# Normalising 96 channels ahead of a convolution and 96 beside it, with band loads, bias loads and filler matmuls moved or cut

## The diff under test

Five things are edited together. (1) Each normalising operation of the front writes channels 0 to 95 only; GpSimd then writes channels 96 to 191 of all 32 columns, and `to_columns(6)` waits for it. (2) All four bands of unit 0 are issued by SyncE as soon as the table of taps is in DRAM, without waiting for x to land; the weights come after them. ScalarE's six bands of units 1 to 3 are issued one by one at steps j = 8 to 15 instead of two at each of j = 1 to 4. (3) The bias and gain loads go from ScalarE's queue, early, to SyncE's queue behind the bands of unit 3. (4) Unit 3 gets its fourth band by DMA instead of a GpSimd copy. (5) Fillers: 44 to 36 at the start, 24 to 8 between the lower and the upper turns, and the 3 in each of steps 8 to 15 are dropped.

```diff
-EARLY = 1
+EARLY = {8: (1, 0), 9: (1, 1), 11: (2, 0), 12: (2, 1), 14: (3, 0), 15: (3, 1)}
+CN = C // 2
-COPIED = (3, 5, 7, 9, 11)
+COPIED = (5, 7, 9, 11)
-BUSY_START, BUSY_WAIT, BUSY_TURN = 44, 24, 3
+BUSY_START, BUSY_WAIT = 36, 8
...
# SyncE
-            sp.wait_ge(ld_x[1], 16 * B)
+            sp.wait_ge(st_ker, 32)
+            sp.wait_ge(blank[0], 1)
+            for i in range(CG):
+                band(0, i)
             # the four weight loads
-            sp.wait_ge(st_ker, 32)
-            for k in range(NU):
+            for k in range(1, NU):
...
+                if k == SLOTS - 1:
+                    # the five bias and gain loads, ahead of this on ScalarE's queue
...
# GpSimd
                 for w in NORM_POOL[q]:
-                    last = pool.tensor_scalar(XN[:, w, :], X[:, w, :], VR[:, w:w + 1], SM[:, w:w + 1], ALU.mult, ALU.add)
+                    last = pool.tensor_scalar(XN[:, w, 0:CN], X[:, w, 0:CN], VR[:, w:w + 1], SM[:, w:w + 1], ALU.mult, ALU.add)
                 last.then_inc(xnP, 1)
+            for w in range(W):
+                last = pool.tensor_scalar(XN[:, w, CN:C], X[:, w, CN:C], VR[:, w:w + 1], SM[:, w:w + 1], ALU.mult, ALU.add)
+            last.then_inc(xnP, 1)
...
# ScalarE: normal() writes 0:CN; in the steps j
-                if j == EARLY:
+                if j in EARLY:
+                    k, c = EARLY[j]
                     act.wait_ge(st_ker, 32)
-                if EARLY <= j < EARLY + SLOTS:
-                    act.wait_ge(blank[j - EARLY], 1)
-                    upper_bands(j - EARLY)
+                    act.wait_ge(blank[k], 1)
+                    upper_band(k, c)
...
# VectorE: normal() writes 0:CN
# TensorE
             for j in range(8, W // 2):
                 pe.wait_ge(ev_x, j - 7)
-                keep_busy(j % 8, ident, P, BUSY_TURN, 2 * C)
...
+                if k == CN // UC:
+                    pe.wait_ge(xnP, STATS + 1)
```

More of the change, by code:

```diff
@@ L271, in _, with band @@
                 sp.dma_start(NATU[:, b * HP:b * HP + H, :], x[b, P:C].rearrange("c (h w) -> c h w", h=H)).then_inc(ld_x[1], 16)
+            def band(k, i):
+                c = i % PC
+                landed = ld_first if k in COPIED and i == 0 else ld_band
+                sp.dma_start(BAND[k % SLOTS][i * W:(i + 1) * W, c, 0:RUN], band_source(k, c)).then_inc(landed[k % SLOTS], 16)
             f1 = w1[0:GROUPS * 3 * RP1, :].rearrange("(g p r) c -> p g (r c)", g=GROUPS, r=3)
             f2 = w2[0:GROUPS * RP2, :].rearrange("(g p) f -> p g f", g=GROUPS)
-            sp.wait_ge(ld_x[1], 16 * B)
+            sp.wait_ge(st_ker, 32)
+            sp.wait_ge(blank[0], 1)
+            for i in range(CG):
+                band(0, i)
             for rp in (slice(0, RP1 // 16 * 16), slice(RP1 // 16 * 16, RP1)):
@@ L285, in _ @@
                     sp.wait_ge(conv, 2 * (k - SLOTS + 1))
-                for c in range(PC):
-                    landed = ld_first if k in COPIED and c == 0 else ld_band
-                    sp.dma_start(BAND[k % SLOTS][c * W:(c + 1) * W, c, 0:RUN], band_source(k, c)).then_inc(landed[k % SLOTS], 16)
+                for i in range(PC):
+                    band(k, i)
+                if k == SLOTS - 1:
+                    sp.dma_start(b1s[:, :], b1.rearrange("(m p) -> p m", p=P), allow_slow_non_contiguous=True).then_inc(ld_b, 16)
+                    sp.dma_start(b2s[:, 0:1], b2[0:P].rearrange("(p o) -> p o", o=1)).then_inc(ld_b, 16)
+                    for e in range(2):
+                        sp.dma_start(b2s[e * C1:(e + 1) * C1, 1:2], b2[P:C].rearrange("(p o) -> p o", o=1)).then_inc(ld_b, 16)
+                    sp.dma_start(gains[:, :], gain).then_inc(ld_b, 16)
             for b in range(B):
@@ L390, in _ @@
             act.activation(tab[:, 0:1], eps[:, 0:1], ACT.Sqrt).then_inc(warm, 1)
[L391 to L395, removed]
             act.wait_ge(ker_step, 9)
@@ L429, in normal @@
                         deviation(q + 1)
-                    last = act.activation(XN[:, w, :], X[:, w, :], ACT.Identity, bias=SM[:, w:w + 1], scale=VR[:, w:w + 1])
+                    last = act.activation(XN[:, w, 0:CN], X[:, w, 0:CN], ACT.Identity, bias=SM[:, w:w + 1], scale=VR[:, w:w + 1])
                 last.then_inc(xnA, 1)
@@ L444, in _ @@
                     w = NORM_ACT[0][j - (W // 2 - 1 - BETWEEN)]
-                    act.activation(XN[:, w, :], X[:, w, :], ACT.Identity, bias=SM[:, w:w + 1], scale=VR[:, w:w + 1])
+                    act.activation(XN[:, w, 0:CN], X[:, w, 0:CN], ACT.Identity, bias=SM[:, w:w + 1], scale=VR[:, w:w + 1])
             for q in range(STATS):
@@ L656, in normal @@
                     if w not in NORM_ACT[q] and w not in NORM_POOL[q]:
-                        v.tensor_scalar(XN[:, w, :], X[:, w, :], VR[:, w:w + 1], SM[:, w:w + 1], ALU.mult, ALU.add).then_inc(xnV, 1)
+                        v.tensor_scalar(XN[:, w, 0:CN], X[:, w, 0:CN], VR[:, w:w + 1], SM[:, w:w + 1], ALU.mult, ALU.add).then_inc(xnV, 1)
             for q in range(STATS):
```

## What the kernel has to compute

```python
# x: (16, 192, 32, 32) float32; W1: (768, 192); W2: (192, 768)
w_sym = (w + rot90(w, 1) + rot90(w, 2) + rot90(w, 3)) * 0.25
x = x + depthwise_conv7x7(layernorm_over_channels(x, eps=1e-6), w_sym)   # padding 3
t = tokens(x)                                     # (16, 1024, 192)
t = t + bitlinear(gelu(bitlinear(layernorm(t, eps=1e-5), W1, b1)), W2, b2)
out = from_tokens(t)
# bitlinear: 5 groups of output rows, sign(W - mean) each; then 5 groups of images,
# y * 128 / (max|y| of the group + eps), clipped
```

## Baseline

| what | us |
|---|---|
| time before, median of 3 runs (lowest to highest) | 178.7 (178.39 to 178.7) |
| the profiled execution's own time | 178.68 |
| its span on the slowest core (core 5) | 176.9 |
| spans of the other cores | 174.3 to 176.0 |
| TensorE matmul busy, core 5 | 146.2 (83%) |
| VectorE busy, core 5 | 136.9 (77%) |
| ScalarE busy, core 5 | 117.7 (67%) |
| GpSimd busy, core 5 | 58.4 (33%) |
| mean granted TensorE clock, die 0 and die 1 | 0.962 and 0.945 |

### One profiled run, no edit

One profiled execution on the slowest core, in us unless ns is written; L12 is line 12 of the kernel. 1 busy time (PEld: TensorE's weight loads), 2 busy tenths in 40 slices (PEclk: granted clock), 3 DMA queues, 4 the chain that ended last, 5 costly groups with the idle time before them and its releaser, 6 DMA issues.

```text
span 176.9 us, 3942 instructions; the slowest of 8 cores (174.3 to 176.9 us)
## 1 busy us (share of the span) xinstructions
PE 146.2 (83%) x1584; PEld 115.6 (65%) x1584; DVE 136.9 (77%) x311; ACT 117.7 (67%) x194; POOL 58.4 (33%) x82
## 2 busy tenths in 40 slices
PE   0267994969999999997889999999989999999300
PEld 0257973859999999997667576646446666666200
DVE  6570489865768678899999899899499999842891
ACT  3000489948794778694678898989699877722660
POOL 8891038905224527073075980000000000000250
PEclk9996999699999999999999999999999999999955
DMA  4992999995799999800000000000000000000097
GB/s 110 241 187 50 159 164 231 269 257 133 213 221 220 230 218 220 188 5 6 2 0 0 4 0 0 2 4 0 0 0 4 0 0 0 6 0 0 30 288 216
DMA packets 5612, 17.14 MB, mean 97 GB/s; under 512 B 2301, under 2 KB 2621, under 8 KB 5594
## 3 DMA queue, kind: packets, MB, share of 16 engines
q1 hardware_dynamic: 3126, 11.90, 28.8%
q10 hardware_dynamic: 2468, 4.99, 12.3%
HBM read 14.34 MB, written 2.55 MB: 95 GB/s over the span
## 4 chain that ended last, share of the span: by engine, by line
PE 57%; DVE 25%; DMA 7%; ACT 4%; issue 2%; ACTq 1%; POOL 1%; DVEq 1%; SPq 0%
PE psum L974 17%; PE psum L1073 12%; PE psum L1111 12%; DMA area<-x 7%; PE psum L1115 6%; DVE ST L627 2%; PE psum L961 2%; DVE ST L713 2%; DVE SB L735 2%; DVE am L797 2%; PE psum L928 2%; PE psum L1062 2%; DVE xn_words L657 1%; PE psum L1059 1%; DVE XT L911 1%
## 5 line engine op out<-in xcount | busy, mean ns | idle before, releaser
L974 PE MATMUL psum<-area,XT 128*105 128x128 f16 x504 | 30.6, 218 | 0.9 <-DVE XT L682 0.9
L974 PEld LDWEIGHTS psum<-area,XT 128*105 128x105 f16 x504 | 29.4, 126 | 1.2 <-issue 1.0
L530 ACT ACTIVATE area<-psum,b1s 128x768 f32<-128x768 f32 x24 | 21.7, 902 | 4.9 <-PE psum L1073 4.0
L381 POOL TENSOR_TENSOR xn_words<-area,XT 64x512 f32<-64x512 f32 x3 | 3.8, 1281 | 62.8 <-ACT area L585 62.8
L797 DVE TENSOR_REDUCE am<-area 128x1 f32<-128x1536 f32 (+2 forms) x14 | 20.9, 1512 | 1.0 <-ACT area L530 0.9
L564 ACT ACTIVATE area<-area,gm 128x768 f32<-128x768 f32 x24 | 20.5, 927 | 1.5 <-DVE gm L844 1.5
L682 DVE TENSOR_TENSOR XT<-psum,XT 64x384 f16<-64x384 f32 x24 | 13.4, 560 | 10.2 <-ACT XT L453 9.8
L924 PE MATMUL psum<-ident 128*128 128x128 f16 x142 | 12.8, 257 | 10.1 <-POOL ident L301 7.7
L413 ACT ACTIVATE X<-psum 105x384 f32<-105x384 f32 x16 | 7.0, 499 | 17.7 <-PE psum L932 16.8
L453 ACT ACTIVATE XT<-psum 64x384 f16<-64x384 f32 x24 | 11.8, 493 | 9.7 <-PE psum L961 9.1
L924 PEld LDWEIGHTS psum<-ident 128*128 128x128 f16 x142 | 11.0, 119 | 10.8 <-POOL ident L301 7.7
(11 more groups left out here) (157 smaller groups left out, 326.8 us busy)
## 6 DMA issues: line engine op xcount, KB each, us to landing
area<-kz_d SPq DMA_DIRECT2D x18, 244.6 KB, 6.8
area<-kz_d ACTq DMA_DIRECT2D x16, 244.6 KB, 7.7
area<-x SPq DMA_DIRECT2D x3, 512.0 KB, 7.6
late<-kz_d SPq DMA_DIRECT2D x6, 244.6 KB, 8.2
out<-XT SPq DMA_DIRECT2D x2, 512.0 KB, 3.6
area<-x SPq DMA_DIRECT2D x3, 256.0 KB, 10.6
out<-xn_words SPq DMA_DIRECT2D x3, 256.0 KB, 3.3
late<-kz_d ACTq DMA_DIRECT2D x3, 244.6 KB, 7.2
```

Of the source, the lines that this page charges most:

```text
L530: act.activation(Y2[s][:, m], m1p[c % 2], ACT.Identity, bias=b1s[:, m:m + 1], scale=1.0).then_inc(ev1, 1)
L974: last = t.matmul(o, XT[:, k * UG + g, pair, a:a + R], BAND[k % SLOTS][:, :, q * KCH + a * KTAP:q * KCH + a * KTAP + 2 * W], start=(a == 0 ...
```

## On the chip

Run time went up by 0.67%.

The changed kernel is slightly slower: the ratio of its time to that of the kernel before is 1.0067, with a 95% interval of 1.0037 to 1.0098, about 1.2 us on 178.7. (The medians of all 20 runs are 180.41 and 178.7 us; the ratio leaves out runs disturbed on one die, so it is smaller than their quotient.)

What follows compares the result with a forecast made beforehand. The prediction took the front to lie whole on the path, with TensorE the limit from the convolution's start; 0.9 + 0.4 + 1.1 - 0.2 = 2.2 us, from 178.7 to 176.5 us, range 175.2 to 178.0.

Steps and rivals of the forecast that it cites:

- A microsecond gained before it should reach the end.: Front, before the convolution: it lies whole on the path, TensorE limits afterwards, so the gain of 2.2 us reaches the end.
- The fillers between the turns: Front, between the turns on TensorE: 24 fillers took 1.34 us on the chain; 16 fewer give about 0.9 us.
- the shorter last operations: VectorE's last five normalising operations: 2.60 us falls by 1.1 us; fillers ahead of the convolution may take 0.2 us back.
- ScalarE's band issues no longer ahead of the first columns: Steps j of the front: two band issues on ScalarE, 0.87 us, no longer hold back the first columns; gain 0.4 us.
- The early bias loads' effect on x: Loads ahead of the front: moving the bias loads may bring x in a little earlier; nothing counted.
- Unit 0's bands now fill a stretch in which the queues moved only 69 GB/s, so I expect no wait for bands.: Band loads: despite one more DMA for unit 3, unit 0's bands use a thin 69 GB/s stretch; no wait expected.
- GpSimd's added operations: GpSimd's 32 operations: some 12 us, wanted only some 15 us after the convolution starts, so off the path.
- a falling clock that doubles the steps: Turns on TensorE: fewer fillers lower the clock, later steps take twice as long, costing some 3 us; slower 0.09.

## Review

### Why the prediction was wrong

The forecast was 176.5 us, with 84% for faster; the time came out 0.67% above the kernel before (interval 0.37 to 0.98%), on the other side; the median was 180.4 us.

The main cause: the new placing of the band and weight loads, with which the convolution's bands come too late for the earlier start, unit 1's first. (The convolution runs in 12 units; the bands are the banded matrices of a unit, four loads each.) In the changed kernel all four bands of unit 0 and then the weights go ahead of unit 1's two lower bands on SyncE's queue, while ScalarE's queue spends its share of the engines on units 1 to 3. Unit 1's bands landed at 38.1 us in the mean of the cores, for a convolution that started at 32.4 and wants them 3.7 us later, at 36.1. Seven of the eight cores waited for them. The convolution grew from 44.2 to 47.6 us, which is 3.4 of the 3.7 us that the front had gained. The number that shows it: with the old placing of bands and biases, and everything else of the change kept, the kernel took 0.9940 of the time before (0.9893 to 0.9986), with a convolution of 44.1 us; with the new placing of the bands and only the biases put back it took 1.0136 (1.0068 to 1.0204), with one of 47.8 us and a wait ahead of unit 1 on every core. Between these two kernels only the placing of the bands and the weights, queue and time of issue, differs. In the mean of the cores they lie 1.8 us apart (173.7 and 175.5 us); the rest of the 2% is the slowest core.

Point by point:

- "A microsecond gained before it should reach the end." This was the premise, and it holds only while no band has to be waited for. It was read from a chain without such a wait, at a start of 36 us in the mean. It held for the mean of the cores with the old placing of the loads: 2.4 us gained at the start gave 2.5 us at the convolution's end. The time is that of the slowest core, and fell by 1.1 us only.
- The fillers between the turns and the shorter last operations, put at 0.9 + 1.1 less 0.2, together 1.8 us. With the half normalisation, the fewer fillers and unit 3's DMA alone, all other loads as before, the start moved by 2.4 us, so these terms were, if anything, too small; the last operations went from 2.60 to 1.51 us, 1.1 as forecast.
- ScalarE's band issues no longer ahead of the first columns, put at 0.4 us. This belongs to the moves of the loads. With these moves alone the start came 1.4 us earlier, but x had landed 1.1 us earlier in that execution, so some 0.3 us is left.
- The early bias loads' effect on x, counted as nothing. The runs show none beyond the scatter: with only the biases put back early the changed kernel's convolution started at 32.1 us, for 32.4 with them late, while the landing of x varied by up to 1.2 us between executions. The front as a whole was forecast too small (2.2 us, measured 3.7, of which 0.6 us is x landing earlier), and the time came out on the slow side all the same.
- "Unit 0's bands now fill a stretch in which the queues moved only 69 GB/s, so I expect no wait for bands." This is the step that failed. The figure for the stretch, 14.2 to 19.3 us, was that of the slowest core and the lowest of the eight; the cores' mean was 123 GB/s before the change and 155 after it, 0.2 MB a core more. What was issued into it is unit 0, whose bands landed at 22.7 us and were wanted at 32.4, while unit 1's moved from 35.6 to 38.1. By 34 us the cores had moved 6.7 MB each in the mean, for 6.6 before the change: up to there the question was not how many bytes, but whose bands come first and when they are wanted. The waits for DMA came to 2.3 us a core, on the slowest core 3.5.
- GpSimd's added operations, put at some 12 us and off the path: they took 13.1 us and were indeed in time for unit 6. But they push its copies back: with the old copy for unit 3 kept, every core waited 1.9 to 2.8 us for it. The change's DMA for unit 3 is what averts this.
- The rival named for the other side, a falling clock that doubles the steps: the granted clock did fall, to 0.50 from 20 to 25 us on every core (before the change it was that low on three of the eight), yet the start came 3.7 us earlier. With each band load cut to half the kernel ran at 0.9882 of the time before with the turns at such a clock too. A cost of the clock is seen only behind the wait: after 3.5 us of it, units ran partly at 1.2 GHz and gave up about 1.6 us more on the slowest core (2.48 for 1.88 us, then 0.91 for 0.53 and 3.92 for 3.29).

What each part of the new placing costs was not taken apart to the end. Order alone is not all of it. With unit 1's bands moved ahead of the weights its wait vanished and others took its place, of up to 1.1 us ahead of unit 2 on five cores and 1.9 to 2.5 us ahead of unit 4 on six, at 1.0059 of the time before. The bias loads, whose issue held SyncE for 17 us on the slowest core of the changed kernel, do not explain the wait for unit 4: with unit 1 moved ahead SyncE issued unit 4's first band on every core the moment it could, and the unit took 12.5 us to land. It took 11.6 us with the new placing and the biases early, and 8.6 with the old placing. The engines also moved less then: from 34 to 46 us, with 6.7 MB a core moved before that in each of the four, 228 GB/s with the old placing and 189, 193 and 201 with the new (unit 1 ahead; the changed kernel; its biases early). Why the new placing moves less is open, and so is what the small bias packets add; the new placing with unit 1 ahead and the biases early was not run. The slowest core also lies further from the mean than before, 177.9 against 175.3 us over the compared runs, where it was 177.1 against 175.2: in the profiled executions a core whose x comes late starts up to 4.3 us after the first one, for 2.6 before. That the mean of the cores is unchanged and the slowest is 0.8 us later is the form that the 0.67% takes.

### What to carry to other kernels

When a change starts a stage earlier, look up when each of its inputs lands and compare it with the new time at which it is wanted; a chain without a wait for them only says that they were in time for the old start. Put loads on a queue in the order in which they are wanted, keep each unit split over both queues, and let nothing that needs no earlier result stand behind a wait that others need; the first of these alone was not enough here. Read how full a stretch is on all cores, not on the slowest. Before one part of a change is taken away in an experiment, ask which other part leans on it.

### What the runs showed of the hardware

A VectorE operation can stand still for a whole GpSimd instruction. Five operations of 105x192 float32, normally about 0.5 us each, took 5.51 us beside a float16 copy of 32x3914 on GpSimd in the kernel before with every band load cut to half, and the longest of them 3.65 us, the copy's own 3.63. On three more cores of that run one operation took 3.69 to 3.72 us beside a copy of 3.44. The Trainium skill, "SBUF — State Buffer", section "SBUF: two separate sides", has VectorE and GpSimd share one pair of ports that is locked for a whole instruction, for some kinds of VectorE operation; four stalls of about the copy's full length agree.

Small loads can hold their issuer. The load of b2, 0.5 KB in 128 pieces, kept SyncE busy for 8.2 us behind ten bands and the weights (5.8 to 9.1 us on the eight cores; ns min/median/max). In the kernel before the same issue took 0.61 to 1.62 us, on ScalarE's queue at 3.0 us. That the full queue is what makes it long is likely and was not tried by itself:

```profile
L298 SPq DMA_DIRECT2D b2s<-b x1: 8224/8224/8224, 23.7 to 23.7; - x1
```

With most of the work on one queue the engines moved less: from 34 to 40 us the cores of the changed kernel moved 198 GB/s in the mean (core 2: 189 at a DMA share of 1.04, nearly all of it on SyncE's queue), and 234 with the old placing of bands and biases (core 2: 200 at 0.87). How much of this is the single queue and how much the small bias packets stays open; with only the biases early it was 209.
